# A graph kernel: in-degrees read from sorted destinations, and the fetch of edge rows moved beside the edge table's build

## The chip, the cores and the metric

The kernel runs on one core of a Trainium2 chip. The metric is the device time of one execution in microseconds; three runs of the kernel before gave 2987.64 to 2989.47, with a median of 2989.28. The program is written engine by engine (TensorE, VectorE, ScalarE, GpSimd, SyncE), with semaphores between them.

## The reference, cut to what matters

Four graph layers, each behind a layer normalization and added to its input, run over 3125 nodes with 16 features and 103,125 edges (50,000 in both directions and a loop at every node). The edges come sorted by destination: `dst` never falls.

```
edge_index = stack([src, dst])
x = x + gcn3(relu(layernorm(x)), edge_index, ...)         # layer 0: three convolutions, in-degree and loops in the norm
x = x + conv_mlp(relu(layernorm(x)), edge_index, ...)     # layer 1
x = x + plain(relu(layernorm(x)), src, dst)               # layer 2
x = x + edge_attention(relu(layernorm(x)), edge_attr_16, ..., src, dst)   # layer 3
```

Layer 0 needs each node's in-degree plus one, layers 2 and 3 the in-degree, and layer 3 the rows of edge attributes in the order in which it works: each node's edges in groups of four, the last group of a node filled up.

## The kernel before, in words

The kernel is a chain of stages, each a block in which every engine has its own list of instructions. A block ends when all five engines are through; then the next begins. In the order of time:

- `build_edges`, first block (lines 203 to 318), the preparation: the edges are cut into 403 groups of 256 and paired with strips of 16 destination columns (GpSimd fetches the groups' sources and destinations with ten indirect DMAs, lines 228 to 235). The dense edge table `edges` (128 partitions, 25 tiles, 3136 columns, bfloat16: one number for each pair of source and destination) is cleared half by GpSimd (line 236) and half by VectorE (line 289), and VectorE writes the 25 diagonals of the loops (line 298).
- `build_edges`, second block (lines 324 to 377), the fill: 600 pairs, in a loop of 15 turns of 40. VectorE makes one-hot matrices (`lo_hot`, line 333, once for five pairs; `q_hot`, line 337, twice a pair), TensorE multiplies them and adds the strip's old contents (lines 358 and 362), ScalarE writes the strip back (line 375). GpSimd and SyncE have nothing to do here.
- `degrees` (line 380): TensorE multiplies a row of ones with the whole table, which gives the column sums, turns them to one node per partition, and VectorE and ScalarE make the two inverse roots of the degrees.
- `edge_groups` (line 478): from the in-degrees VectorE and TensorE work out, with a histogram of 25 steps (lines 577 to 579 and 532), where each of the 128 x 220 groups of four edges starts (`start`, `q_run`). SyncE writes two lists to HBM and reads one back, shifted by one (line 612), for the marks of missing slots (lines 597 to 599).
- `layer0` (line 650): three sparse products with the table on TensorE (line 645), with small work between them. Beside it, GpSimd and SyncE run the loop of `Fetch` (line 435): GpSimd gathers edge rows with indirect DMAs, four to a turn and 128 rows in each, into two buffers in turn, and SyncE stores each turn to `edges_order`. A turn copies its four columns of indices first (line 451). 46 of the 56 turns lie in layer 0's block.
- `layer1_nodes` (line 812): the dense part of layer 1 in five rounds. The last ten turns of the fetch lie here, two in each round, queued in SyncE's list behind the round's own stores (line 852).
- `layer1_sum`, `layer1_post`, `layer2`, `attention`: not touched. `layer1_sum` is the first to read `edges_order`.

The order of the work on each engine is the order of the program text; nothing plans it.

Of the kernel before, what the change touches and what calls it, by code (L numbers as in the profile page):

```python
# [49 lines left out]
BANKS = 8  # L50

# [20 lines left out]
FETCH0 = GORDER // TURN // 2 - 5  # L72
# [3 lines left out]
assert GORDER >= GSTEPS and GSTEPS <= 256 and (2 * CHUNKS) * (COLS // (2 * CHUNKS)) == COLS  # L76
assert PAIR_TILES * P >= TURNS * BODY and QW <= 512 and 2 * HALFQ <= 512
# [28 lines left out]
def program(nc, io, out):  # L106
    with ExitStack() as ctx:
# [26 lines left out]
        with ExitStack() as graph:  # L134
# [5 lines left out]
            build_edges(nc, io, keep, d, sem)  # L140
            degrees(nc, io, keep, d, sem)
            with nc.sbuf_tensor("start", [P, GORDER], I32) as keep["start"]:
                with ExitStack() as fetching:
                    fetch = Fetch(nc, fetching, io, keep, d, sem)
# [9 lines left out]
def build_edges(nc, io, keep, d, sem):  # L154
# [6 lines left out]
    ident, ones, edges = keep["ident"], keep["ones"], keep["edges"]  # L161
    with ExitStack() as ctx:
        def sb(name, shape, dt=F32):
            return ctx.enter_context(nc.sbuf_tensor(name, shape, dt))

        loT = sb("loT", [P, PAIR_TILES * P, 2], BF16)
        qT = sb("qT", [P, 2, PAIR_TILES * P])
        lane = sb("lane", [P, P, 2 * HOTS], BF16)
        qcol = sb("qcol", [P, QW], BF16)
        strip = sb("strip", [1, (PAIR_TILES + 1) * P], I32)  # L170
        ident_b = sb("ident_b", [P, P], BF16)
        b_consts, b_cast, b_blank = sem("b_consts"), sem("b_cast"), sem("b_blank")
        b_loaded, b_pairs, b_gather, b_stripdma = sem("b_loaded"), sem("b_pairs"), sem("b_gather"), sem("b_stripdma")
        b_dve, b_pe, b_evac = sem("b_dve"), sem("b_pe"), sem("b_evac")
        with ExitStack() as prep:
            def tb(name, shape, dt=F32):
                return prep.enter_context(nc.sbuf_tensor(name, shape, dt))

            ends = tb("ends", [1, GROUPS], I32)
            laneI = tb("laneI", [P, P], I32)  # L180
            qcolI = tb("qcolI", [P, QW], I32)
            pairI = tb("pairI", [P, PAIR_TILES], I32)
            groupI = tb("groupI", [1, GROUPS], I32)
            groupF = tb("groupF", [1, GROUPS])
            cut = tb("cut", [1, GROUPS])
            pair = tb("pair", [P, PAIR_TILES])
            below = tb("below", [P, GROUPS])
            gidx = tb("gidx", [P, PAIR_TILES])
            gidxI = tb("gidxI", [P, PAIR_TILES], I32)
            first = tb("first", [P, PAIR_TILES])  # L190
            stripI = tb("stripI", [P, PAIR_TILES + 1], I32)
            turnI = tb("turnI", [P, PAIR_TILES], I32)
            own = tb("own", [P, PAIR_TILES])
            apart = tb("apart", [P, PAIR_TILES])
            middle = tb("middle", [P, 1])
            srcg = tb("srcg", [P, PAIR_TILES, GROUP], I32)
            dstg = tb("dstg", [P, PAIR_TILES, GROUP], I32)
            t1 = tb("t1", [P, PAIR_TILES, GROUP])
            t2 = tb("t2", [P, PAIR_TILES, GROUP])
            cuts = prep.enter_context(nc.psum_tensor("cuts", [P, GROUPS], F32))  # L200
            tr = prep.enter_context(nc.psum_tensor("tr", [P, PAIR_TILES, 4, P], F32))

            with nc.Block() as block:
                @block.sync
                def _(sp):

                    sp.dma_start(ends[:, :], io["group_ends"]).then_inc(b_loaded, 16)

                    sp.wait_ge(b_pairs, 1)
                    sp.dma_start(d["strip_of_pair"].rearrange("k p -> p k"), stripI[:, :],  # L210
                                 allow_slow_non_contiguous=True).then_inc(b_stripdma, 16)
                    sp.wait_ge(b_stripdma, 16)
                    sp.dma_start(strip[:, :], d["strip_of_pair"].rearrange("(a k) p -> a (k p)", a=1)
                                 ).then_inc(b_stripdma, 16)
                    sp.wait_ge(b_stripdma, 32)

                @block.gpsimd
                def _(pool):
                    nc.gpsimd.iota(laneI[:, :], [[1, P]], base=0, channel_multiplier=0)
                    nc.gpsimd.iota(qcolI[:, :], [[1, QW]], base=-HALFQ, channel_multiplier=0)  # L220
                    nc.gpsimd.iota(groupI[:, :], [[1, GROUPS]], base=1, channel_multiplier=0)
                    nc.gpsimd.iota(pairI[:, :], [[P, PAIR_TILES]], base=0, channel_multiplier=1)
                    nc.gpsimd.memset(ones[:, :], 1.0)
                    nc.gpsimd.memset(ident[:, :], 0.0).then_inc(b_consts, 1)
# [210 lines left out]
class Fetch:  # L435
# [36 lines left out]
    def wait_stored(self, sp, pairs):  # L472

        for v in range(2):
            sp.wait_ge(self.stored[v], 16 * pairs)
# [1570 lines left out]
```

## Time and profile before

| | us |
|---|---|
| median of three runs | 2989.28 |
| the profiled execution | 2990.51 |
| its span | 2988.8 |
| TensorE busy | 2360.6 (79%) |
| VectorE busy | 2194.0 (73%) |
| ScalarE busy | 1712.1 (57%) |
| GpSimd busy | 1430.7 (48%) |

The profile is of one execution. Its span goes from the first to the last instruction; the profiled execution's own time is a little longer. A row of the timeline gives the start and the length of an instruction, or of several like ones in a row (x5), and in brackets how long the engine idled before it and what ended that. PE is TensorE, DVE VectorE, ACT ScalarE, POOL GpSimd, SP SyncE; a q behind the name is the engine's queue of waits and DMA issues. L12 is line 12 of the kernel.

### The profile page before, as it was taken

To read this page: it belongs to the slowest core of one execution; us is meant where nothing else is said; L and a number is where in the kernel's file an instruction comes from. 1 tells how busy PE (TensorE), PEld (TensorE's weight loads), DVE (VectorE), ACT (ScalarE), POOL (GpSimd) and SP (SyncE) were. 2 spreads that over 40 slices of the span, in tenths; PEclk is the share of its full clock that TensorE was granted. 3 is DMA by queue.
4 is the path that set the end of the run, shared out by engine and by line. 5 is a ranking of instruction groups with operands and counts; after the bars stand their busy time and mean duration, and the time that the engine had idled before them with its cause. 6 is when DMAs were issued, how large, how long until landed. Compare 5 with 4: busy or idle time off the path is not lost. (4 is left out here: it accounts for less than half of the span.)

```text
span 2988.8 us, 38722 instructions
## 1 busy us (share of the span) xinstructions
PE 2360.6 (79%) x8098; PEld 1041.4 (35%) x8099; DVE 2194.0 (73%) x3661; ACT 1712.1 (57%) x6713; POOL 1430.7 (48%) x1220
## 2 busy tenths in 40 slices
PE   1888888677565999764889889998988998999860
PEld 1444444244343555331333333333333333333320
DVE  7999993322033555014999999999999999999966
ACT  0777772000011111106888888888888888888823
POOL 3000000476633000007777777777777777777503
PEclk9999998786766999875888877888778887778875
DMA  1000000222335444201222222222222222222213
GB/s 18 0 0 0 0 0 3 58 85 86 90 101 172 140 149 142 94 18 21 70 66 75 66 84 70 66 75 66 83 71 66 74 67 73 78 70 66 70 67 94
DMA packets 122372, 201.38 MB, mean 67 GB/s; under 512 B 55271, under 2 KB 76664, under 8 KB 116448
## 3 DMA queue, kind: packets, MB, share of 16 engines
q1 hardware_dynamic: 84320, 170.52, 16.4%
q0 software_dynamic: 38016, 30.45, 5.6%
q8 instruction: 15, 0.25, 0.0%
q14 instruction: 21, 0.17, 0.0%
HBM read 72.73 MB, written 128.17 MB: 67 GB/s over the span
## 5 line engine op out<-in xcount | busy, mean ns | idle before, releaser
L1481 POOL DMA_INDIRECT hs<-h_table,gix x880 | 1132.0, 1286 | 357.9 <-issue 249.0
L1574 ACT ACTIVATE e<-wps,hs 128x32 f32<-128x32 f32 x5632 | 1017.6, 435 | 184.0 <-PE wps L1505 142.9
L1505 PE MATMUL wps<-w_edge,ef 18*128 18x512 f32 x1760 | 632.4, 803 | 209.0 <-DVE e L1611 103.9
L1527 PE MATMUL slot_sums<-e,ident 128*128 128x512 f32 x1408 | 746.7, 679 | 9.4 <-DVE e L1676 7.0
L1527 PEld LDWEIGHTS slot_sums<-e,ident 128*128 128x128 f32 x1408 | 289.0, 216 | 488.1 <-issue 447.0
L1505 PEld LDWEIGHTS wps<-w_edge,ef 18*128 18x128 f32 x1760 | 177.5, 225 | 618.6 <-ACT e L1574 255.5
L358 PE MATMUL acc<-q_hot,lo_hot 128*128 128x400 bf16 x1200 | 305.6, 336 | 48.6 <-DVE q_hot L337 46.9
L375 ACT CAST edges<-acc 128x400 f32 x600 | 293.6, 492 | 58.4 <-PE acc L362 31.4
L1611 DVE TENSOR_TENSOR e<-wps,hs 128x2048 f32<-128x2048 f32 x132 | 301.6, 2285 | 23.9 <-PE wps L1505 23.4
L337 DVE TENSOR_SCALAR q_hot<-qcol,qT 128x400 bf16<-128x400 bf16 x1200 | 293.4, 316 | 9.3 <-PE acc L362 9.0
L456 POOL DMA_INDIRECT got<-in_edge_rows,ix x224 | 226.8, 1013 | 100.7 <-issue 53.5
L1584 ACT ACTIVATE e<-e 128x1024 f32<-128x1024 f32 x220 | 242.9, 1113 | 26.0 <-DVE e L1658 15.9
L1658 DVE TENSOR_TENSOR e<-e,shifts 128x1024 f32<-128x1024 f32 x220 | 256.6, 1216 | 0.0
L1676 DVE TENSOR_TENSOR e<-e 128x1024 f32<-128x1024 f32 x220 | 253.3, 1217 | 0.0
L1035 PE MATMUL acc<-edges,msg_parts 128*128 (+1 forms) x1050 | 210.1, 355 | 25.4 <-DMA msg_parts<-msg 25.4
L514 POOL IOTA q_laneI<- 128x256 int32 x1 | 0.3, 341 | 470.7 <-ACTq L511 470.7
L362 PE MATMUL acc<-edges,ident_b 128*128 x600 | 202.6, 338 | 17.1 <-ACT edges L375 17.0
L645 PE MATMUL acc<-edges,parts 128*128 x875 | 173.5, 363 | 48.2 <-DVE mean L769 21.1
L358 PEld LDWEIGHTS acc<-q_hot,lo_hot 128*128 128x128 bf16 x1200 | 130.1, 139 | 82.2 <-DVE q_hot L337 59.7
L1062 ACT COPY efT<-tr 128x512 f32<-128x512 f32 x56 | 32.8, 585 | 213.6 <-PE tr L1044 213.6
L1226 POOL MEMSET blank<- 1x512 f32 x1 | 0.5, 514 | 318.6 <-POOLq L1125 318.6
L1035 PEld LDWEIGHTS acc<-edges,msg_parts 128*128 128x128 bf16 x1050 | 103.3, 98 | 113.4 <-DMA msg_parts<-msg 25.8
(327 smaller groups left out, 2064.7 us busy)
## 6 DMA issues: line engine op xcount, KB each, us to landing
rows_state<-states SPq DMA_DIRECT2D x44, 1280.0 KB, 4.6
rows_shift<-shifts SPq DMA_DIRECT2D x44, 640.0 KB, 3.0
edges_order<-got SPq DMA_DIRECT2D x56, 256.0 KB, 2.6
got_order<-edges_order SPq DMA_DIRECT2D x56, 256.0 KB, 2.9
ef_order<-efT SPq DMA_DIRECT2D x56, 256.0 KB, 3.0
hs<-h_table,gix POOLq DMA_INDIRECT x880
ef<-ef_order SPq DMA_DIRECT2D x44, 320.0 KB, 2.9
msg<-m_parts SPq DMA_DIRECT2D x10, 480.0 KB, 4.7
```

Of the source, the lines that this page charges most:

```text
L337: ins = nc.vector.tensor_scalar(q_hot[:, k % HOTS, s, :], qcol[:, :], qT[:, s, at], None, ALU.is_equal)
L358: nc.tensor.matmul(total, lo_hot[:, k // HOTS % 2, :, k % HOTS * 2 + s], q_hot[:, k % HOTS, s, :], start=(s == 0), stop=False)
L375: nc.scalar.copy(edges[:, :, bass.ds(s16, W)], acc[:, k % BANKS, 0:QW].rearrange("p (t w) -> p t w", w=W)).then_inc(taken, 1)
L1035: ins = nc.tensor.matmul(acc[:, bass.ds(j - f * CHUNKS, 1), 0:CW], parts[:, f, k, a, :], edges[:, k, bass.ds((j - f * CHUNKS) * CW, CW)], ...
L1481: nc.gpsimd.indirect_dma_start(out=hs[u][:, s, :], out_offset=None, in_=d["h_table"], in_offset=bass.IndirectOffsetOnAxis(ap=gix[u][:, s:s ...
L1505: nc.tensor.matmul(wps[:, bank, :], ef[u][k:k + KM, g * P:(g + 1) * P], w[k:k + KM, :], start=True, stop=True).then_inc(a_mult, 1)
L1527: ins = nc.tensor.matmul(sums[:, g % 2, :], ident[:, :], e[u][:, g * SLOTS + c, :], start=(c == 0), stop=(c == SLOTS - 1))
L1574: ins = nc.scalar.mul(e[u][:, s, at], wps[:, bank, at], hs[u][:, s, f:f + 1])
L1584: nc.scalar.activation(e2, e2, ACT.Exp).then_inc(a_exp, 1)
L1611: nc.vector.tensor_tensor(e[u][:, s0:s1, :].rearrange("p s (i c) -> p (s i) c", c=2 * F), wps[:, 0:s1 - s0, :].rearrange("p s (i c) -> p ( ...
L1658: nc.vector.tensor_tensor(e2, e2, bc(shift(u, g), 1, SLOTS), ALU.subtract).then_inc(a_sub, 1)
L1676: ins = nc.vector.tensor_tensor(pair[:, :, 1, :], pair[:, :, 0, :], pair[:, :, 1, :], ALU.mult)
```

## The change

Two things change.

First, the in-degrees no longer come from the finished table. `degrees` is gone. Since `dst` is sorted, the rank of a node, the number of edges whose destination is smaller, gives the in-degree as the difference of two neighbours. The preparation (`prepare_pairs`) works out the ranks in two steps: ScalarE compares the last destinations of the 403 groups with each node (25 Sign passes, each of which also writes out its sum), GpSimd fetches with 25 indirect DMAs the group in which each node's first edge lies, and ScalarE compares those (25 more passes). TensorE shifts the ranks by one node with two small products, and VectorE subtracts. The input `x` is loaded here too.

Second, with the in-degrees known early, `edge_groups` moves ahead of the fill, and the whole fetch of edge rows moves into the fill's block (`fill_edges`). GpSimd's and SyncE's parts are written out, 56 turns each, with three buffers instead of two and with indices taken straight from `start`; layer 0 and the node stage have no fetch any more. The read-back for the missing slots moves to the head of the fill's SyncE list and to the end of its VectorE list. The two roots of the degrees are made in `edge_groups`.

With it go some moves. The preparation's working arrays borrow the last four tiles of the table, so these are cleared by GpSimd in `edge_groups`, and ScalarE writes their diagonals. Of the other 21 tiles GpSimd clears ten, now ahead of its gathers, and VectorE eleven. The comparisons of VectorE that find the groups write out their sums themselves, where each was followed by a reduction. The histogram's one-hot matrices use ten buffers instead of 25, with a wait on the product five steps back.

```diff
+LENT = 4
-            build_edges(nc, io, keep, d, sem)
-            degrees(nc, io, keep, d, sem)
...
-                    edge_groups(nc, io, keep, d, sem)
-                    layer0(nc, io, keep, d, sem, fetch)
-                    layer1_nodes(nc, io, keep, d, sem, fetch)
+                pairs = pair_tiles(nc, building)
+                prepare_pairs(nc, io, keep, d, sem, pairs)
+                edge_groups(nc, io, keep, d, sem, pairs)
+                fill_edges(nc, io, keep, d, sem, pairs, Fetch(nc, building, io, pairs, d, sem))
+            layer0(nc, io, keep, d, sem)
+            layer1_nodes(nc, io, keep, d, sem)
...
+def prepare_pairs(nc, io, keep, d, sem, pairs):
+    BLANK = TILES * 10 // 25
+    MORE = BLANK + TILES * 8 // 25
+    SET = 5
...
+            @block.gpsimd
...
+                nc.gpsimd.memset(edges[:, 0:BLANK, :].rearrange("p t c -> p (t c)").bitcast(I32), 0
+                                 ).then_inc(b_blank, 1)
+                pool.wait_ge(b_pairs, 1)
...
+                pool.wait_ge(b_groups, 1)
+                for t in range(TILES):
+                    r = t // SET
+                    if r >= 2 and t % SET == 0:
+                        pool.wait_ge(b_fine, (r - 1) * SET)
+                    nc.gpsimd.indirect_dma_start(
+                        out=rows[:, r % 2, t % SET, :], out_offset=None,
+                        in_=io["dst"].rearrange("(g e) -> g e", e=GROUP),
+                        in_offset=bass.IndirectOffsetOnAxis(ap=coarseI[:, t:t + 1], axis=0),
+                    ).then_inc(b_rows[r % 2], 16)
...
+            @block.scalar
+            def _(act):
+                act.wait_ge(b_node, 1)
+                act.wait_ge(b_last, 1)
+                for t in range(TILES):
+                    if t >= 2:
+                        act.wait_ge(b_coarse, t - 1)
+                    nc.scalar.activation(sign[:, t % 2, :], last[:, :], ACT.Sign, bias=half_less[:, t:t + 1],
+                                         accum_out=coarse[:, t:t + 1]).then_inc(b_coarse, 1)
+                act.wait_ge(b_coarse, TILES)
+                for t in range(TILES):
+                    r = t // SET
+                    if t % SET == 0:
+                        act.wait_ge(b_rows[r % 2], 16 * SET * (r // 2 + 1))
+                    if t >= 2:
+                        act.wait_ge(b_fine, t - 1)
+                    nc.scalar.activation(sign[:, t % 2, 0:GROUP], rows[:, r % 2, t % SET, :], ACT.Sign,
+                                         bias=half_less[:, t:t + 1], accum_out=fine[:, t:t + 1]).then_inc(b_fine, 1)
...
+                dve.wait_ge(b_fine, TILES)
+                v.then(nc.vector.tensor_scalar(fine[:, :], fine[:, :], -0.5, 0.5 * GROUP, ALU.mult, ALU.add))
+                nc.vector.scalar_tensor_tensor(rank[:, 0:TILES], coarse[:, :], float(GROUP), fine[:, :],
+                                               ALU.mult, ALU.add).then_inc(b_rank, 1)
+                dve.wait_ge(b_rank, 1)
+                dve.wait_ge(b_after, 1)
+                v.then(nc.vector.tensor_tensor(indeg[:, :], after[:, :], rank[:, 0:TILES], ALU.subtract))
...
+def fill_edges(nc, io, keep, d, sem, pairs, fetch):
...
+            @block.sync
+            def _(sp):
+                sp.dma_start(following[:, :], d["start_wide"][1:GTOTAL + 1].rearrange("(p g) -> p g", p=P)
+                             ).then_inc(q_short, 16)
+                for turn in range(fetch.TURNS):
+                    fetch.store(sp, turn)
+                fetch.wait_stored(sp)
+
+            @block.gpsimd
+            def _(pool):
+                for turn in range(fetch.TURNS):
+                    fetch.gather(pool, turn)
...
+                v = Line(dve, q_missing)
+                dve.wait_ge(q_short, 16)
+                v.then(nc.vector.tensor_tensor(following[:, :], following[:, :], run[:, 1, :], ALU.subtract))
+                for c in range(1, SLOTS):
+                    v.then(nc.vector.tensor_scalar(missing[:, 0:GSTEPS, c], following[:, :], float(c), None, ALU.is_le))
                 dve.wait_ge(taken, RUNS + TURNS * BODY)
...
-def degrees(nc, io, keep, d, sem):
...
 class Fetch:
...
+    TURNS = GORDER // TURN
+    ROOMS = 3
...
+    def gather(self, pool, turn):
+        v, n = turn % self.ROOMS, turn // self.ROOMS
+        if n:
+            pool.wait_ge(self.stored[v], 16 * n)
+        for g in range(turn * TURN, (turn + 1) * TURN):
+            self.nc.gpsimd.indirect_dma_start(
+                out=self.got[v][:, g % TURN, :], out_offset=None, in_=self.edge_rows,
+                in_offset=bass.IndirectOffsetOnAxis(ap=self.start[:, g:g + 1], axis=0)).then_inc(self.gathered[v], 16)
+
+    def store(self, sp, turn):
+        v, n = turn % self.ROOMS, turn // self.ROOMS
+        sp.wait_ge(self.gathered[v], 16 * TURN * (n + 1))
+        sp.dma_start(self.edges_order[turn * P:(turn + 1) * P, :],
                      self.got[v][:, :, :].rearrange("p g n -> p (g n)")).then_inc(self.stored[v], 16)
...
 def edge_groups(nc, io, keep, d, sem, pairs):
...
+                nc.gpsimd.memset(edges[:, TILES - LENT:TILES, :].rearrange("p t c -> p (t c)").bitcast(I32), 0
+                                 ).then_inc(q_blank, 1)
...
+                    at = t % (2 * SET)
+                    if t >= 2 * SET and t % SET == 0:
+                        dve.wait_ge(q_hist, t - SET)
...
+                v.add(nc.vector.reciprocal(deg[:, 0, :], raw[:, 0, :]))
+                v.add(nc.vector.reciprocal(deg[:, 2, :], raw[:, 1, :]))
...
-                dve.wait_ge(q_out, 96)
-                v.then(nc.vector.tensor_tensor(following[:, :], following[:, :], run[:, 1, :], ALU.subtract))
...
+            @block.scalar
+            def _(act):
+                act.wait_ge(q_raw, 1)
+                nc.scalar.activation(raw[:, :, :], raw[:, :, :], ACT.Sqrt).then_inc(q_sqrt, 1)
+                act.wait_ge(q_blank, 1)
+                for t in range(TILES - LENT, TILES):
+                    w = min(P, COLS - t * P)
+                    ins = nc.scalar.copy(edges[:, t, t * P:t * P + w], ident[:, 0:w])
...
-                with sp.Fori(0, FETCH0) as i:
-                    for v in range(2):
-                        fetch.store(sp, i, v)
                 sp.wait_ge(c_w, 16 * 12)
-                fetch.wait_stored(sp, FETCH0)
```

## Rows read from the trace of the kernel before

**Rows 1.** Timeline, layer 0's end (start us, us, engine, line, operation, idle before).

```profile
824.13 0.94 POOL L456 DMA_INDIRECT got<-in_edge_rows,ix  x1 [0.30 <-issue]
...
831.30 0.57 DVE L619 TENSOR_REDUCE mean<-x_sb 128x25 f32<-128x400 f32 x1 [43.57 <-PEq L679]
```

**Rows 2.** VectorE's timeline: fill's last, groups' first, layer 0's first instruction.

```profile
469.08 0.37 DVE L344 TENSOR_TENSOR edges<-edges 128x400 bf16 x1 [2.73 <-issue]
...
516.63 0.35 DVE L542 TENSOR_SCALAR ng<-indeg 128x25 f32<-128x25 f32 x1 [0.55 <-PEq L394]
...
551.21 2.73 DVE L763 MEMSET parts<- 128x3200 uint32 x1 [1.52 <-DVEq L511]
```

**Rows 3.** Timeline of the edge groups: a small product, the read-back, the marks.

```profile
518.49 0.60 PE L529 MATMUL q_small<-ng,ones 128*128 128x25 f32 x2
...
545.94 0.35 SPq L612 DMA_DIRECT2D q_following<-start_wide  x1
...
548.39 1.30 DVE L599 TENSOR_SCALAR missing<-q_following 128x220 bf16<-128x220 f32 x3
```

**Rows 4.** Waits of VectorE in the fill (us in total, times, longest us).

```profile
DVE lo_hot L333 <- PE acc L362: 15.0, 29, 0.7
DVE q_hot L337 <- PE acc L362: 9.0, 15, 0.6
```

**Rows 5.** Groups by line, fill (busy us, mean ns | idle us, releasers).

```profile
L375 ACT CAST edges<-acc 128x400 f32 x600 | 293.6, 492 | 58.4 <-PE acc L362 31.4 <-issue 0.3
L337 DVE TENSOR_SCALAR q_hot<-qcol,qT 128x400 bf16<-128x400 bf16 x1200 | 293.4, 316 | 9.3 <-PE acc L362 9.0
...
L333 DVE TENSOR_TENSOR lo_hot<-lane,loT 128x1280 bf16<-128x1280 bf16 x120 | 98.4, 820 | 15.7 <-PE acc L362 15.0 <-PEq L348 0.6
```

**Rows 6.** Timeline of the preparation: GpSimd's mask and clearing, VectorE's last instruction.

```profile
2.54 0.85 POOL L226 TENSOR_SCALAR_AFFINE_SELECT ident<-ident 128x128 f32<-128x128 f32 x1 [0.16 <-POOL ident L224]
...
29.98 15.88 POOL L236 MEMSET edges<- 128x18912 int32 x1
...
65.56 0.43 DVE L318 CAST loT<-tr 128x256 bf16<-128x256 f32 x1
```

**Rows 7.** Timeline of VectorE and GpSimd: gathers beside VectorE's instructions, three places.

```profile
836.27 5.09 DVE L933 TENSOR_TENSOR edges<-edges,ident 128x128 bf16<-128x128 bf16 x25
836.47 0.94 POOL L456 DMA_INDIRECT got<-in_edge_rows,ix  x1 [0.30 <-issue]
...
838.44 3.77 POOL L456 DMA_INDIRECT got<-in_edge_rows,ix  x1 [0.81 <-POOL ix L451]
...
859.00 0.83 DVE L943 TENSOR_SCALAR m<-m 128x1280 f32<-128x1280 f32 x1
...
879.52 0.98 POOL L456 DMA_INDIRECT got<-in_edge_rows,ix  x1 [0.81 <-POOL ix L451]
879.53 0.84 DVE L943 TENSOR_SCALAR m<-m 128x1280 f32<-128x1280 f32 x1
...
1413.96 5.76 DVE L1676 TENSOR_TENSOR e<-e 128x1024 f32<-128x1024 f32 x5
...
1416.30 1.96 POOL L1481 DMA_INDIRECT hs<-h_table,gix  x1 [0.30 <-issue]
```

**Rows 8.** DMA issues by line (count, KB each, median us from issue to landing).

```profile
msg<-m_parts SPq DMA_DIRECT2D x10, 480.0 KB, 4.7
...
got<-in_edge_rows,ix POOLq DMA_INDIRECT x224, 2.6
```

**Rows 9.** Timeline of GpSimd in layer 0: the index copies that open two turns.

```profile
568.33 0.19 POOL L451 COPY ix<-start 128x4 int32 x1
...
574.05 0.19 POOL L451 COPY ix<-start 128x4 int32 x1
```

**Rows 10.** Timeline of SyncE: the last message stores, the next stage's first loads.

```profile
948.02 1.29 SPq L849 DMA_DIRECT2D msg<-m_parts  x2
...
955.86 0.80 SPq L994 DMA_DIRECT2D msg_parts<-msg  x2
```

More of the change, by code:

```diff
@@ L71 @@
 BIG = 1e30
-FETCH0 = GORDER // TURN // 2 - 5
 FAR = 1 << 20
@@ L151, in program, with pair_tiles, sb @@
         attention(nc, io, keep, d, sem, out)
-def build_edges(nc, io, keep, d, sem):
-    ident, ones, edges = keep["ident"], keep["ones"], keep["edges"]
+def pair_tiles(nc, ctx):
+    def sb(name, shape, dt=F32):
+        return ctx.enter_context(nc.sbuf_tensor(name, shape, dt))
+    return {
+        "loT": sb("loT", [P, PAIR_TILES * P, 2], BF16),
+        "qT": sb("qT", [P, 2, PAIR_TILES * P]),
+        "lane": sb("lane", [P, P, 2 * HOTS], BF16),
+        "qcol": sb("qcol", [P, QW], BF16),
+        "strip": sb("strip", [1, (PAIR_TILES + 1) * P], I32),
+        "ident_b": sb("ident_b", [P, P], BF16),
+        "start": sb("start", [P, GORDER], I32),
+        "run": sb("q_run", [P, 2, GSTEPS]),
+        "following": sb("q_following", [P, GSTEPS]),
+    }
@@ L162, in build_edges @@
+def fill_edges(nc, io, keep, d, sem, pairs, fetch):
+    edges, missing = keep["edges"], keep["missing"]
+    loT, qT, lane, qcol, strip, ident_b = (pairs[n] for n in ("loT", "qT", "lane", "qcol", "strip", "ident_b"))
+    run, following = pairs["run"], pairs["following"]
     with ExitStack() as ctx:
@@ L487, in edge_groups @@
+def edge_groups(nc, io, keep, d, sem, pairs):
+    ones, indeg, deg, missing = keep["ones"], keep["indeg"], keep["deg"], keep["missing"]
+    start, run, edges, ident = pairs["start"], pairs["run"], keep["edges"], keep["ident"]
+    SET = 5
     with ExitStack() as ctx:
@@ L508, in edge_groups @@
         offs = ctx.enter_context(nc.psum_tensor("q_offs", [P, 2], F32))
-        q_const, q_dve, q_ng, q_small, q_hot, q_hist, q_tot, q_offs, q_done, q_out = (
-            sem("q_" + n) for n in "const dve ng small hot hist tot offs done out".split())
+        q_const, q_dve, q_ng, q_small, q_hot, q_hist, q_tot, q_offs, q_done, q_out, q_raw, q_sqrt, q_blank, q_loops = (
+            sem("q_" + n) for n in "const dve ng small hot hist tot offs done out raw sqrt blank loops".split())
         with nc.Block() as block:
@@ L690, in _ @@
                                  ).then_inc(c_w, 16)
-                with sp.Fori(0, FETCH0) as i:
-                    for v in range(2):
-                        fetch.store(sp, i, v)
                 sp.wait_ge(c_w, 16 * 12)
-                fetch.wait_stored(sp, FETCH0)
-            @block.gpsimd
-            def _(pool):
-                for v in range(2):
-                    fetch.gather(pool, 0, v)
-                with pool.Fori(1, FETCH0) as i:
-                    for v in range(2):
-                        fetch.gather_again(pool, i, v)
             @block.scalar
@@ L850, in _ @@
                                      parts[:, :, :, f * P:(f + 1) * P]).then_inc(n_dm, 16)
-                    for v in range(2):
-                        fetch.store(sp, FETCH0 + c, v)
                 sp.wait_ge(n_dh, 16 * ROUNDS)
                 sp.wait_ge(n_dm, 32 * ROUNDS)
-                fetch.wait_stored(sp, fetch.PAIRS)
-            @block.gpsimd
-            def _(pool):
-                for c in range(ROUNDS):
-                    for v in range(2):
-                        fetch.gather_again(pool, FETCH0 + c, v)
             @block.tensor
```

435 lines of the change are left out of this document (199 added, 236 removed).

## The prediction

> **What bounds the kernel now.** The busy shares and the forty slices of the page come first: no engine is the bound over the whole span, and what comes behind the convolution's node stage, two thirds of it, is untouched by the diff. So I read the stages in front of that one by one: the timeline where a stage ends, then VectorE's waits and the groups by line in the fill loop. The reader is to see four things. Ahead of the normalization that opens the node stage VectorE idles 43.57 us, from 787.73 to 831.30, and no data is late: GpSimd issues gathers of edge rows until 825.07, and a stage ends only when all engines have [rows 1]. From the fill's last VectorE instruction (ends 469.45) to layer 0's first (551.21) the degree pass and the edge groups take 81.8 us [rows 2]. The edge groups end with a read-back that SyncE issues at 545.94 and with some 1.7 us of VectorE behind it [rows 3]. And in the fill loop VectorE sets the pace: it waits for TensorE 44 times, 24 us in sum [rows 4], and its two groups fill the rest [rows 5].
>
> **The change, part by part.** The sum is made against the profiled execution, 2990.5 us (span 2988.8), which is 1.2 above the median of the runs, 2989.3.
>
> *Behind the fill.* The degree pass goes and the groups move ahead of the fill. Of the 81.8 us one change of stage stays, 1.5 as ahead of layer 0's first instruction [rows 2]: -80.3.
>
> *Groups ahead of the fill.* They took from 516.08 (the first row less its 0.55 of idle time) to 545.94, when the read-back starts: 29.9 us [rows 2, 3]. The read-back and its four instructions go into the fill's block. New in VectorE's line are two small scalings and two reciprocals, at 0.2 to 0.35 each (the groups' first instruction has 0.35): 1.0. GpSimd's clearing of the four lent tiles, 15.88 x 4/12 = 5.3 us by its row [rows 6], and ScalarE's four diagonal copies lie beside VectorE's 75 histogram instructions, which touch neither; without that cover they would cost about 7. Sum: +30.9.
>
> *Preparation.* It ended with VectorE at 65.99 [rows 6]. VectorE's own chain gets shorter: it waited for GpSimd's clearing until 45.86, and that clearing is now ten tiles and lies ahead of the gathers. Late next is a chain on GpSimd. Its mask started at 2.54; with one more numbering, two fills and two masks ahead the clearing starts at about 4.4 and takes 15.88 x 10/12 = 13.2, to 17.6. Ten gathers at 1.25 (0.94, and 0.30 of idle time [rows 7]) end at 30.1, and 25 gathers of destination rows behind them at 61.4. Some are held up by VectorE's diagonal copies and conversions, which lay between 45.86 and the transposes' end at 65.99 and now run in those 31 us. The hold-up is between 0 and 15; I take 5, as long instructions let a gather through at their end (below). The last rows land 2.6 us after their issue [rows 8], at 68.1; five Sign passes of ScalarE on the last set, between 0.49, as its fill copies [rows 5], and 0.8 for the sum that each also writes out, make 3; three VectorE instructions at 0.2 and two small products at 0.60 [rows 3] make 1.8, and 0.6 goes to the semaphores: 73.5, with 67 and 82 as ends. The 25 Sign passes over the group ends, 20 us at 0.8, lie beside the clearing and the ten gathers. Sum: +7.5.
>
> *Fetch beside the fill.* Before, a turn of four gathers took 5.72 (568.33 to 574.05), and each began with a copy of its indices [rows 9]. Written out, a turn is 4 x 1.25 and a semaphore, 5.1; 56 turns are 286 us. VectorE's instructions hold a gather up. In a row of five products of two SBUF tensors, some 1.14 us apart, a gather that came 0.07 after the third began took 1.96 and not 0.94: it got in where the third ended [rows 7]. In the fill a gather then waits for the rest of one running instruction, 0.12 on the mean in a q_hot (293.4/1200 = 0.24) and 0.4 in a lo_hot (0.82), so 0.18 over both; 224 x 0.18 = 40. The fetch takes 326 of the fill's 403 us (65.99 to 469.45) and is hidden, with 77 to spare. Its 56 stores wait on SyncE, which has nothing else there. The other way round a gather costs VectorE little: a scaling that started 0.01 after a gather took 0.84, and 0.83 without one [rows 7]. I take 0.02 x 224 = 4; the ends are 0 and, if a gather shut VectorE out for all of its 0.94, 210.
>
> The Trainium skill's SBUF — State Buffer, section Who interferes with whom, says that of a VectorE instruction in a two-port mode and a GpSimd instruction the one that starts first has the shared ports for its whole length, and the other blocks. The gather behind the product agrees with it, the scaling behind a gather (0.84, not 1.7) does not: by the rule the fill would be up to 210 us longer, by the row 4.
>
> *End of the fill.* The read-back's four instructions stand behind the loop, 1.7 us [rows 3], and ScalarE's last copies still run then: +0.6 (0 to 1.7).
>
> *Layer 0.* Without the fetch only the change of stage, 0.6, is left behind 787.73; layer 0's weights were loaded long before: -43.0.
>
> *Node stage.* The last two stores of edge rows leave SyncE's queue. Of the two message stores issued from 948.02 on, 0.65 apart, the second lands 4.7 after its issue, at 953.4; with 0.5 for the change of stage the next load comes at 953.9 and not at 955.86 [rows 8, 10]: -2.0.
>
> Sum: -80.3 + 30.9 + 7.5 + 4 + 0.6 - 43.0 - 2.0 = -82.3, that is 2908.2 for such an execution and 2907 for a median.
>
> **Rivals.** *The fetch starves and outlasts the fill* (the other side). VectorE's instructions in the fill are short and follow each other without a gap. In the one such row with gathers beside it, 25 products 0.20 apart, a gather issued at 838.44 ended 0.85 after the row did (841.36), so it lost some fourteen boundaries; one issued at 836.47 in the same row took its 0.94 [rows 7]. If in the fill a gather gets in only where VectorE waits for TensorE, 44 do [rows 4], and 180 follow at 5.1/4 = 1.28 each: +230, 3137. If one gets in at each of the 120 lo_hot too, 60 are left: +77, 2984. It decides where fewer than 160 get in within the fill (64 left x 1.28 = 82), a mean of 2.5 us a gather; to be hidden needs 1.8. Against it: beside VectorE's products of 1 us a gather came in at the first boundary.
>
> The Trainium skill's SBUF — State Buffer, section Summary: rules for kernel authors, advises against hiding a GpSimd-issued transfer under VectorE in its fast modes, because its descriptors starve there. By that rule this rival's time comes true; the row at 838.44 is on its side and the one at 836.47 is not.
>
> *Gathers hold VectorE up.* At 0.94 each the fill takes 210 more, less the 24 that it waits anyway: 3090. At 0.1 to 0.3 each it is 22 to 67, 2926 to 2970. The scaling at 879.53 speaks against both; for them speaks only that no q_hot is in the trace beside a gather.
>
> *The stage's end does not move:* something else than the fetch holds layer 0's end. Then only some 39 us go, 2950. Against it: GpSimd and SyncE do nothing else there.
>
> **How the numbers follow.** Hidden fetch, 2907: 0.64, with a range of its own of 2896 to 2922 (preparation 67 to 82, VectorE held up by 0 to 9). Fetch late with fewer than 64 gathers left, up to 2985: 0.07. Starved beyond that: 0.15. VectorE held up by 0.1 to 0.3 a gather: 0.08; by 0.94: 0.03. Stage's end: 0.03. A measurement of this kernel tells about 6 us (0.2%) from no change. Faster is 0.64 + 0.07 + 0.08 + 0.03 less 0.02 at the border, 0.80; same 0.02; slower 0.15 + 0.03 = 0.18. The range from 2890 to 2990 leaves out the starved cases and VectorE held up by 0.94.
>
> **What would show it.** Right: a fill of 403 to 412 us with q_hot still at 316 ns mean, gathers there of 1.1 to 1.2 us, and GpSimd's last gather of edge rows well ahead of the fill's end; a preparation whose last VectorE instruction, behind the product of the ranks, ends between 67 and 82; layer 0 followed by the node stage within 1 us. Wrong: gathers in the fill over 1.8 us from start to start, GpSimd as the engine that the change of stage behind the fill waits for, or q_hot longer or further apart.

## The result

The kernel after takes 2911.71 us, median of 8 runs (2909.17 to 2916.22), against 2988.46 (2984.14 to 2989.60) for the kernel before on the same chip: a ratio of 0.9745, 95% interval 0.9734 to 0.9756. Predicted were 2907 and a range of 2890 to 2990. The profiled execution took 2910.14 us (span 2908.4), 80.4 less than that of before; the prediction had 82.3. The sum came out, but not all of its terms. Stage by stage, from the same instructions in both traces (us):

| Term of the prediction | predicted | measured | how it is read |
|---|---|---|---|
| Behind the fill | -80.3 | -80.7 | 81.8 from the fill's last VectorE instruction to layer 0's first [rows 2]; now 518.10 to 519.13 |
| Groups ahead of the fill | +30.9 | +35.0 | 83.14 to 118.76, less the 0.64 that stood there before |
| Preparation | +7.5 | +17.2 | its end, 65.99 [rows 6] to 83.14 |
| Fill with its read-back | +4.6 | -3.5 | 66.63 to 469.45 = 402.8; 118.76 to 518.10 = 399.3 |
| Layer 0 | -43.0 | -43.5 | 551.21 to 831.30 [rows 1, 2]; 519.13 to 755.73 |
| Node stage | -2.0 | -6.7 | 831.30 to 955.94; 755.73 to 873.68 |
| Behind it | 0 | +1.9 | the rest of the span, 2032.86 and 2034.72 |
| Sum | -82.3 | -80.4 | |

The stages' ends in the timeline of after (columns as in [rows 1]):

```profile
415.29 0.95 POOL L524 DMA_INDIRECT got<-in_edge_rows,start  x1 [0.30 <-issue]
...
517.73 0.37 DVE L470 TENSOR_TENSOR edges<-edges 128x400 bf16 x1 [1.16 <-issue]
...
519.13 2.73 DVE L831 MEMSET parts<- 128x3200 uint32 x1 [1.03 <-PEq L432]
...
755.73 0.57 DVE L699 TENSOR_REDUCE mean<-x_sb 128x25 f32<-128x400 f32 x1 [0.55 <-PEq L759]
```

GpSimd's last gather of edge rows ends at 416.2, 102 us ahead of the fill's end. Layer 0 starts 1.03 behind the fill, and the node stage's normalization 0.55 behind layer 0, where 43.57 of idle time stood [rows 1].

The preparation and the start of the groups in the same view:

```profile
3.57 13.36 DVE L334 CAST own<-turnI 128x5 f32<-128x5 int32 x1
3.67 13.23 POOL L265 MEMSET edges<- 128x15760 int32 x1
...
27.42 1.11 POOL L270 DMA_INDIRECT edges<-in_src,gidxI  x1 [10.51 <-DVE first L365]
...
81.35 0.18 DVE L405 TENSOR_SCALAR fine<-fine 128x25 f32<-128x25 f32 x1 [16.11 <-ACT sign L322]
...
82.96 0.18 DVE L410 TENSOR_TENSOR indeg<-after,rank 128x25 f32<-128x25 f32 x1 [1.21 <-PE after L302]
...
85.01 5.36 POOL L587 MEMSET edges<- 128x6304 int32 x1
85.03 5.38 DVE L615 TENSOR_SCALAR raw<-indeg 128x25 f32<-128x25 f32 x1
```

Two VectorE instructions on a handful of numbers take as long as GpSimd's clearing beside them: a cast of five columns 13.36 us, a scaling of 25 columns 5.38. GpSimd's clearing ends at 16.90, near the 17.6 of the prediction, but the gathers start at 27.42, since their row numbers come from VectorE's line, and that stood still.

The fill, groups by line and VectorE's waits, after (columns as in [rows 5] and [rows 4]):

```profile
L501 ACT CAST edges<-acc 128x400 f32 x600 | 295.4, 492 | 129.6 <-PE acc L488 105.2
L458 DVE TENSOR_SCALAR q_hot<-qcol,qT 128x400 bf16<-128x400 bf16 x1200 | 304.5, 325 | 1.0 <-PE acc L488 0.9
L524 POOL DMA_INDIRECT got<-in_edge_rows,start x224 | 229.2, 1023 | 96.7 <-issue 68.0 <-POOLq L575 28.7
```

```profile
DVE lo_hot L454 <- PE acc L488: 8.7, 19, 1.1
DVE q_hot L458 <- PE acc L488: 0.9, 3, 0.4
```

The gathers take 1.02 us and follow each other at 1.33. q_hot got longer, 325 ns instead of 316 [rows 5], but VectorE's waits for TensorE fell from 24.0 us [rows 4] to 9.6. Why they were there is in two lines of before that the prediction had not read, one of ScalarE's groups and one of TensorE's waits in the fill:

```profile
L375 ACT ACT_TABLE_LOAD x15 | 19.2, 1283 | 96.6 <-PE acc L362 96.6
```

```profile
PE acc L362 <- ACT edges L375: 17.0, 15, 1.2
```

ScalarE loads its function table in every turn of the fill's loop, 15 times, and 15 times TensorE waits for it. In after the rank's Sign passes and the root of the degrees use ScalarE ahead of the loop, and the fill has no such load.

### The profile page after: what moved, and what is told of

It reads as the page before. It is cut to its first block and busy times, and to the rows that moved or that the text cites. A ratio compares the mean times of both kernels' runs of the same rounds, so it can differ in the third digit from the quotient of the medians.

```text
span 2908.4 us, 37722 instructions
## 1 busy us (share of the span) xinstructions
PE 2312.1 (79%) x7879; PEld 1011.7 (35%) x7880; DVE 2212.4 (76%) x3656; ACT 1727.4 (59%) x6803; POOL 1450.4 (50%) x1195
## 3 DMA queue, kind: packets, MB, share of 16 engines
q14 instruction: 123, 1.01, 0.1%
## 5 line engine op out<-in xcount | busy, mean ns | idle before, releaser
L1564 PE MATMUL wps<-w_edge,ef 18*128 18x512 f32 x1760 | 622.9, 787 | 219.0 <-DVE e L1670 104.0
L458 DVE TENSOR_SCALAR q_hot<-qcol,qT 128x400 bf16<-128x400 bf16 x1200 | 304.5, 325 | 1.0 <-PE acc L488 0.9
L524 POOL DMA_INDIRECT got<-in_edge_rows,start x224 | 229.2, 1023 | 96.7 <-issue 68.0
L780 ACT ACTIVATE agg<-acc 48x448 f32<-48x448 f32 (+1 forms) x21 | 11.3, 539 | 207.8 <-PE acc L725 207.8
```

The costliest lines, as they stand in the source:

```text
L458: ins = nc.vector.tensor_scalar(q_hot[:, k % HOTS, s, :], qcol[:, :], qT[:, s, at], None, ALU.is_equal)
L1564: nc.tensor.matmul(wps[:, bank, :], ef[u][k:k + KM, g * P:(g + 1) * P], w[k:k + KM, :], start=True, stop=True).then_inc(a_mult, 1)
```

## The experiments

Their stages, in us of the profiled execution. "To the fill" runs from the preparation's end to VectorE's first instruction in the fill, "fill" from that to VectorE's last one there, "layer 0" and "node stage" between the instructions named in the table above. The kernel after stands in the first row; e3, e5 and e8 ran once, so their traces are read and their times are not compared.

| Kernel | preparation ends | to the fill | fill | layer 0 | node stage | time | ratio to before, 95% interval |
|---|---|---|---|---|---|---|---|
| after | 83.14 | 35.62 | 399.34 | 236.6 | 117.9 | 2911.71 | 0.9745 (0.9734 to 0.9756) |
| e1_table_ahead | 66.20 | 0.63 | 386.43 | 280.1 | 124.6 | 2973.39 | 0.994 (0.9923 to 0.9956) |
| e2_vector_clears | 70.08 | 35.87 | 400.46 | 236.0 | 117.8 | 2897.90 | 0.9693 (0.9677 to 0.9709) |
| e3_pieces | 85.66 | 35.61 | 401.58 | 236.4 | 117.9 | 2914.58 | one run |
| e4_fetch_in_layer0 | 83.25 | 35.73 | 387.56 | 299.4 | 123.3 | 2965.61 | 0.9917 (0.990 to 0.9933) |
| e5_pieces_gap | 75.93 | 35.65 | 399.23 | 237.1 | 123.2 | 2908.61 | one run |
| e6_no_gpsimd_clearing | 70.00 | 30.93 | 400.11 | 237.0 | 118.1 | 2893.83 | 0.9688 (0.9673 to 0.9702) |
| e7_shared_clearing | 66.96 | 31.16 | 400.79 | 237.5 | 118.2 | 2890.74 | 0.9672 (0.9659 to 0.9685) |
| e8_one_wait_a_group | 85.50 | 35.80 | 392.39 | 237.2 | 123.3 | 2911.24 | one run |
| e9_together | 66.66 | 30.94 | 392.77 | 236.2 | 117.7 | 2885.96 | 0.9663 (0.9649 to 0.9677) |

**e1, the table ahead of the loop, in the kernel before.**

```diff
...
+                @block.scalar
+                def _(act):
+                    act.wait_ge(b_consts, 1)
+                    nc.scalar.copy(ahead[:, :], ones[:, 0:1]).then_inc(b_evac, 1)
+                    act.wait_ge(b_evac, 1)
```

> The kernel before, with one copy of a column by ScalarE in the preparation, so that its function table is there ahead of the fill loop. In the trace of before the loop holds 15 table loads of 1.28 us, one a turn, and 15 waits of TensorE for ScalarE, 17.0 us in sum; the trace of after has none in the loop. Theory: each load stands in ScalarE's line, TensorE waits for the eviction behind it and VectorE for TensorE (24 us in 44 waits). Without them the fill, 402.8 us from VectorE's first instruction to its last, comes to 380 to 388, and the profiled execution from 2990.5 to some 2968 to 2976. Rival: ScalarE's 600 copies of 0.49 us (294 us) leave it room for the loads, and VectorE's 24 us come from its double buffers; then the fill stays within 3 us of 402.8 and the time within 0.1%.

VectorE's waits in the fill:

```profile
DVE lo_hot L340 <- PE acc L369: 11.5, 29, 0.6
...
DVE q_hot L344 <- PE acc L369: 0.4, 1, 0.4
```

The 15 loads are gone, the 24.0 us of waits are 11.9, the fill is 386.4 and not 402.8, and the time 16 us less. So the loads cost the kernel before 16.4 us, 1.1 each. The rival falls. The change took the loads away too, which the prediction doesn't have.

**e2, VectorE clears what GpSimd cleared in the preparation.**

```diff
-    BLANK = TILES * 10 // 25
+    BLANK = 0
...
-                nc.gpsimd.memset(edges[:, 0:BLANK, :].rearrange("p t c -> p (t c)").bitcast(I32), 0
-                                 ).then_inc(b_blank, 1)
...
-                dve.wait_ge(b_blank, 1)
```

> The kernel after, with the ten tiles that GpSimd clears at the start of the preparation cleared by VectorE instead (8 tiles ahead of the group numbers, 13 behind them). In the trace of after a cast of 128x5 by VectorE takes 13.36 us while GpSimd's clearing of 13.23 runs, and the ten gathers start at 27.42. Theory: GpSimd's clearing holds VectorE's instruction for its whole length. Then the cast takes 0.17, the ten gathers start at about 14.2, the preparation ends at 69 to 72 instead of 83.1, and the time falls by 11 to 14 us against the after, to some 2898 (0.970 of before). Rival 1: the cast waits for something else that ends at that moment (the load of the group ends, or constants); then it stays long and the preparation ends at 80 or later, time 2908 to 2912. Rival 2: the clearing in VectorE's line (13 us more there) takes the place of the hold: the end of its conversions, 60.2, would go to 60 to 63 and leave the end at 83 only if it is the bound, which the Sign passes that end at 81.3 speak against.

```profile
3.57 0.18 DVE L332 CAST own<-turnI 128x5 f32<-128x5 int32 x1
...
14.24 1.10 POOL L268 DMA_INDIRECT edges<-in_src,gidxI  x1 [10.51 <-DVE first L363]
```

The timeline shows the cast at 0.18 and the gathers at 14.24, and the preparation ends 13.1 us earlier. So the hold is what delayed the gathers; rival 1 falls. Of rival 2 a little shows: VectorE's line now ends last, its last copy of a transpose at 68.82 with no idle time behind it, while ScalarE's last Sign pass ended at 67.03.

**e3, the clearing in ten pieces.**

```diff
-                nc.gpsimd.memset(edges[:, 0:BLANK, :].rearrange("p t c -> p (t c)").bitcast(I32), 0
-                                 ).then_inc(b_blank, 1)
+                for t in range(BLANK):
+                    ins = nc.gpsimd.memset(edges[:, t, :].bitcast(I32), 0)
+                ins.then_inc(b_blank, 1)
```

> The kernel after, with GpSimd's first clearing (13.23 us) cut into ten pieces of 1.32 us. Theory (the hold lasts as long as the one GpSimd instruction): VectorE's cast takes 1.4 us at most, its next instructions get in between pieces, each held by at most one piece; the chain of some fifteen small instructions ahead of the ten gathers then ends between 17 and 27, and the preparation between 73 and 82. Rival (VectorE is out until GpSimd's clearing is done as a whole): the cast still ends at about 17 and the preparation at 83.

```profile
3.57 13.71 DVE L335 CAST own<-turnI 128x5 f32<-128x5 int32 x1
3.67 13.58 POOL L266 MEMSET edges<- 128x1576 int32 x10
...
46.19 2.92 DVE L383 CAST edges<-ident 128x128 bf16<-128x128 f32 x21
46.36 3.62 POOL L281 DMA_INDIRECT rank_rows<-in_dst,coarseI  x1 [0.30 <-issue]
```

My theory fell: the cast did not come in at the end of a piece, but was held over all ten, which follow each other without a gap. The rival came true. The other direction is in the same timeline: a gather that began 0.17 after the first of 21 copies by VectorE took 3.62 and ended 0.87 after the last of them (49.11). In e8, whose edit lies elsewhere, a gather at the same place took 3.62 too; in after, e4 and e5 one took 0.94 to 1.01. So it starves in two of the five traces where one began there, and in these two the preparation ends some 2.5 later than in after (85.66 and 85.50); what decides is open.

**e5, the same pieces, each waiting for the one ahead.**

```diff
-                nc.gpsimd.memset(edges[:, 0:BLANK, :].rearrange("p t c -> p (t c)").bitcast(I32), 0
-                                 ).then_inc(b_blank, 1)
+                for t in range(BLANK):
+                    nc.gpsimd.memset(edges[:, t, :].bitcast(I32), 0).then_inc(b_blank, 1)
+                    pool.wait_ge(b_blank, t + 1)
...
-                dve.wait_ge(b_blank, 1)
+                dve.wait_ge(b_blank, BLANK)
```

> The kernel after, with GpSimd's first clearing in ten pieces of 1.36 us as before, but each piece now waits for the one ahead of it, which leaves GpSimd idle between them (0.16 us where such a wait stands in the trace). With pieces back to back VectorE's cast was held 13.71 us, over all ten. Theory A (VectorE is held only until GpSimd stops for a moment): the cast takes 1.5 us at most, its followers get in at gaps, the ten gathers start between 18 and 26 instead of 27.4, and the preparation ends between 74 and 82. Theory B (VectorE is held as long as GpSimd has any of this clearing to do): the cast ends with the tenth piece, at 18 to 20, and the preparation at 84 to 87.

```profile
3.57 1.54 DVE L335 CAST own<-turnI 128x5 f32<-128x5 int32 x1
3.67 15.49 POOL L266 MEMSET edges<- 128x1576 int32 x10
5.14 1.44 DVE L336 CAST pair<-pairI 128x5 f32<-128x5 int32 x1
6.61 0.17 DVE L337 SCALAR_TENSOR_TENSOR pair<-own,pair 128x5 f32<-128x5 f32 x1
...
8.27 1.54 DVE L342 TENSOR_SCALAR ends<-ends 1x403 int32<-1x403 int32 x1
9.84 0.57 DVE L344 TENSOR_TENSOR cut<-ends,groupI 1x403 f32<-1x403 int32 x1
...
13.99 0.64 DVE L349 TENSOR_SCALAR_CACHE_REDUCE below<-cuts,pair 128x403 bf16<-128x403 f32 x1
...
17.33 0.15 DVE L353 TENSOR_SCALAR middle<-middle 128x1 f32<-128x1 f32 x1
...
17.75 1.43 DVE L355 CAST gidxI<-gidx 128x5 int32<-128x5 f32 x1
17.83 1.35 DVE L356 TENSOR_TENSOR first<-pair,gidx 128x5 f32<-128x5 f32 x1
```

Taken one by one, a piece is 1.41 long. In e3 the pieces start 1.35 apart, each before the one ahead is through; here each starts 0.06 after the one ahead has ended. Four pieces, those in whose time VectorE's casts and scalings of 400 columns and more came in, took 1.51 to 1.97. So a recorded pause of 0.06 us lets VectorE in, one instruction a pause: theory A. The rows also tell which are held: casts and scalings of one SBUF tensor with more than one column wait for a pause. The first two instructions on two tensors (0.17, 0.57, as in e2), the comparison that reads PSUM (0.64) and a scaling of one column (0.15, as in e2) run beside the clearing at their own length. The subtraction at 17.83, right behind a held cast, ends together with it; whether it was held itself the row doesn't tell.

The Trainium skill's SBUF — State Buffer, section Who interferes with whom, says that casts and scalings in a two-port mode contend with GpSimd, that a product of two tensors has no such mode, and that whichever starts first keeps the shared ports for its whole length. The traces agree on casts, scalings and the instructions on two tensors, but for the scaling of one column, which was not held. On who starts first they don't bear it out: the cast is recorded 0.10 ahead of the clearing (3.57 and 3.67) and was held all the same. On the length they go further, as ten instructions without a pause held the cast like one (13.71 us).

**e4, the written-out fetch in layer 0.** Moved whole, with two rooms.

```diff
...
-                fill_edges(nc, io, keep, d, sem, pairs, Fetch(nc, building, io, pairs, d, sem))
-            layer0(nc, io, keep, d, sem)
...
+                    fill_edges(nc, io, keep, d, sem, pairs)
+                with ExitStack() as fetching:
+                    layer0(nc, io, keep, d, sem, Fetch(nc, fetching, io, pairs, d, sem))
...
-    ROOMS = 3
+    ROOMS = 2
```

> The kernel after, with the written-out fetch moved whole from the fill to layer 0 (two rooms instead of three, as SBUF there holds no third). Theory: the place is what pays. Layer 0 needs 236.6 us of its own; 56 turns of 5.1 us and a tail are 290, at 5.7 a turn 325, so layer 0 grows by 53 to 90 us; the fill, without gathers, comes from 399.3 to 385 to 390, since 224 gathers cost VectorE about 11 us there (q_hot 325 ns instead of 316); in sum 2940 to 2985. Rival 1: the written-out code alone pays, and the fetch hides beside layer 0 nearly as well: within 10 us of 2910. Rival 2: the gathers cost the fill nothing, and it stays at 397 to 400.

GpSimd's group in layer 0, by line:

```profile
L519 POOL DMA_INDIRECT got<-in_edge_rows,start x224 | 219.6, 980 | 487.4 <-POOLq L434 417.0 <-issue 69.4 <-DMA edges_order<-got 0.9
```

GpSimd waits 0.9 us for a room, so two rooms don't slow it; the 224 gathers take 290 us, and layer 0 grows by 62.8. The fill without gathers takes 387.6, 11.8 less than with them: 0.053 us a gather. (Five more traces with after's loop have fills of 399.2 to 401.6, so it could be up to 14.0.) So by the trace the place pays 62.8 less 11.8, 51 us; the times differ by 53.9, with 5.4 more in the node stage, of which more below. Beside layer 0 the written-out code still outlasts the stage. Both rivals fall.

**e6, no clearing by GpSimd at all.** e2, with ScalarE clearing the lent tiles in the groups.

```diff
-                nc.gpsimd.memset(edges[:, TILES - LENT:TILES, :].rearrange("p t c -> p (t c)").bitcast(I32), 0
-                                 ).then_inc(q_blank, 1)
+                nc.scalar.activation(edges[:, TILES - LENT:TILES, :].rearrange("p t c -> p (t c)").bitcast(F32),
+                                     ones[:, 0:1].broadcast_to([P, LENT * (COLS + W) // 2]), ACT.Copy, scale=0.0
+                                     ).then_inc(q_blank, 1)
```

> The kernel with VectorE clearing in the preparation (2897.9, 0.9693 of before), and in the groups the four lent tiles cleared by ScalarE instead of GpSimd. In the trace there VectorE's scaling of 128x25 takes 5.37 us beside GpSimd's 5.36. Theory: GpSimd's clearing holds it; with ScalarE's the scaling takes 0.18, the groups (35.6 us from the preparation's end to the fill) become 30.3, and the time 2892.5, 0.9675. Rival: a long write of any engine into this table holds VectorE; then the scaling stays at 5 us or more and the time at 2897 to 2900.

```profile
71.88 0.17 DVE L610 TENSOR_SCALAR raw<-indeg 128x25 f32<-128x25 f32 x1
...
72.44 5.44 ACT L671 ACTIVATE edges<-ones 128x6304 f32<-128x6304 f32 x1
...
74.62 0.18 DVE L627 TENSOR_SCALAR q_hi<-gend 128x25 f32<-128x25 f32 x1
74.83 0.18 DVE L629 CAST q_hiI<-q_hi 128x25 int32<-128x25 f32 x1
```

The scaling takes 0.17 and the groups 30.9, 4.9 less than in e2. It ended before ScalarE's clearing of the same tiles began, so it is no test of the rival. The casts and scalings of the same size that lie beside that clearing are: they take 0.18. ScalarE's clearing holds none of them, and the rival falls.

**e7, the clearing shared.**

```diff
-    MORE = BLANK + TILES * 8 // 25
...
+    MORE = TILES * 5 // 25
+    ACTS = TILES * 7 // 25
...
-                pool.wait_ge(b_pairs, 1)
+                pool.wait_ge(b_blank, 1)
...
+                nc.scalar.activation(edges[:, TILES - LENT - ACTS:TILES - LENT, :].rearrange("p t c -> p (t c)").bitcast(F32),
+                                     ones[:, 0:1].broadcast_to([P, ACTS * (COLS + W) // 2]), ACT.Copy, scale=0.0
+                                     ).then_inc(b_cleared, 1)
                 act.wait_ge(b_coarse, TILES)
...
-                v.add(nc.vector.tensor_copy(gidxI[:, :], gidx[:, :]))
+                nc.vector.tensor_copy(gidxI[:, :], gidx[:, :]).then_inc(b_blank, 1)
...
-                v.add(nc.vector.memset(edges[:, MORE:TILES - LENT, :], 0.0))
+                v.add(nc.vector.memset(edges[:, MORE:TILES - LENT - ACTS, :], 0.0))
...
```

> As the kernel without GpSimd's clearing, and three more edits in the preparation: the ten gathers wait for the group numbers alone (1.6 us earlier), VectorE clears 5 tiles ahead of the rank's group numbers instead of 8, and ScalarE clears 7 tiles between its two rows of Sign passes, since VectorE's own line had become the bound there (its copies of the transposes end at 68.8 without idle time, one instruction ahead of the rank). Theory: GpSimd's gathers are the bound again, 35 at 1.25 us from 12.6 on and 4 to 5 of hold-up, the preparation ends at 66 to 68, 2 to 4 us earlier; time 2889 to 2891, 0.9665. Rival: ScalarE's clearing delays its Sign passes on the first set of rows and with them the gathers that need the room; then 2892 to 2896.

The preparation ends at 66.96, as expected; the time's interval lies below that of after and overlaps e6's, so that by the times the gain on e6 isn't shown.

**e8, one wait a group.**

```diff
-        q_hot = sb("q_hot", [P, HOTS, 2, QW], BF16)
+        q_hot = sb("q_hot", [P, 2 * HOTS, 2, QW], BF16)
...
-                        dve.wait_ge(multiplied, i * BODY + (BODY + k + 1 - HOTS))
                         if k % HOTS == 0:
+                            dve.wait_ge(multiplied, i * BODY + (BODY + k - HOTS))
...
```

> The kernel after, with a second set of q_hot tiles, so that VectorE waits for TensorE once ahead of each group of ten q_hot and one lo_hot (120 waits) instead of once ahead of every two q_hot (600). In the fill of after 224 gathers took 1023 ns on the mean, 151 of them the 0.95 that they take alone, beside q_hot of some 0.24 that follow each other. Theory (a gather gets in where VectorE stops at a wait, however short): without the 600 waits a gather is held until the end of a group, 1.5 us on the mean and up to 3; some 120 to 130 come in within the fill, the rest follow at 1.25 each, and the fill's stage grows by 100 to 140 us, to 3010 to 3050. Rival (it gets in at most ends of an instruction, wait or not): the gathers stay at 1.0 to 1.2 us, GpSimd's last one ends about 100 us ahead of the fill's end, and the time is 2905 to 2920.

```profile
L458 DVE TENSOR_SCALAR q_hot<-qcol,qT 128x400 bf16<-128x400 bf16 x1200 | 308.4, 331 | 0.0
...
L524 POOL DMA_INDIRECT got<-in_edge_rows,start x224 | 230.6, 1030 | 96.9 <-issue 68.0 <-POOLq L575 28.9
```

```profile
DVE lo_hot L454 <- PE acc L488: 1.1, 3, 0.6
```

After e5 I held that a gather, too, needs a pause. It does not: with the waits between the q_hot gone the gathers take 1.03, as before. They get in while instructions follow each other at once; whether between two of them or beside one, the trace doesn't tell. The fill is 7 us shorter, and VectorE's waits for TensorE in it are 1.1 instead of 9.6. The profiled execution is no shorter than that of after, as the preparation ends 2.4 later (the gather named at e3) and the node stage takes 5.3 more, neither of which the edit touches.

**e9, e7 and e8 in one.**

> The kernel with the shared clearing and that with a second set of q_hot tiles in one. The first ends its preparation at 66.96 instead of 83.14 and its groups take 31.2 instead of 35.6; the second took 392.4 us for the fill where after took 399.3, since VectorE no longer waits for TensorE there (13 us of waits became 5). If the two gains are independent: 2890.7 less 7, some 2884 (0.965). Rival: with VectorE's waits gone the fill is held by TensorE or ScalarE, whose evictions come at the same times as before, and the gain of 7 was GpSimd's gathers falling otherwise; then the fill stays at 397 to 401 and the time at 2889 to 2892.

The preparation of the one and the fill of the other stand together, 66.66 and 392.8. So the fill's gain holds a second time, and the rival falls. At 2885.96 the kernel beats before and after: its interval ends at 0.9677, that of after starts at 0.9734. It overlaps e7's, so that what the second set of tiles adds is shown by the fill in the traces, and not by the times.

## Why the prediction held, and which of its steps did not

- **Behind the fill, layer 0.** Right: -80.7 and -43.5, the two largest terms, within 0.5 of what their rows gave.
- **Fetch beside the fill.** Right that it is hidden: 297 us from its first gather (119.07) to its last's end, against the 326 worked out, mostly since a gather is held 0.08 us and not 0.18. The rival that lets the gathers starve did not come true in the fill, not even without VectorE's waits between the q_hot (e8). What a gather costs VectorE was mis-sized: 0.053 us and not 0.02, 11.8 and not 4 (e4). By the rule of the Trainium skill's SBUF — State Buffer, section Who interferes with whom, it would have been up to 210; the measurement is far nearer to the row. (The product that the prediction set beside that rule has no two-port mode, as said at e5, so its gather is no instance of the rule as told there.) The advice of the Trainium skill's SBUF — State Buffer, section Summary: rules for kernel authors, not to hide a GpSimd-issued transfer under VectorE's fast modes does not hold for this fill, by e4 and e8.
- **The fill itself.** The step that failed is that it would only gain length. The prediction's "it waits for TensorE 44 times, 24 us in sum" was read to the first releaser and no further; TensorE for its part waited behind ScalarE's table loads, which made the fill 16.4 us longer (e1). With 11.8 for the gathers and 1.1 that is left (387.56 in e4 less 386.43 in e1) the fill is 3.5 shorter, where 4.6 longer was predicted. The 1.1 isn't the read-back, which had 0.6: at the last `lo_hot`, ahead of the read-back's instructions, e4 is 1.05 behind e1 already, 0.8 of it from the third on. What makes that is open.
- **Preparation.** The step that failed is the start of the chain on GpSimd, set at the end of the clearing, 17.6, because "VectorE's own chain gets shorter". The gathers started at 27.42: the clearing moved ahead of them lay in VectorE's way, and their row numbers came from there, which cost 13 us (e2). The chain itself was sized well, 55.7 from its first gather to the end (27.42 to 83.14) against 55.9 (17.6 to 73.5). The end, 83.1, lies just outside the step's own 67 to 82.
- **Groups.** 30.9 was right for the code without GpSimd's clearing (e6: 30.3 with the 0.64 off). The clearing was set at nothing, "beside VectorE's 75 histogram instructions, which touch neither", but it lay beside one scaling and cost about 5. What it touches was asked of the data alone. The rule of the Trainium skill's SBUF — State Buffer, section Who interferes with whom, which the prediction weighed for the gathers, was not asked here, where by the rows it fits: the clearing starts at 85.01, the scaling at 85.03.
- **Node stage.** Of the -6.7 the two stores that left the queue give 1.4 (from VectorE's last m_parts, ending at 947.99 and 867.17, to the next stage). The rest goes with TensorE's granted clock, in the second slice of 20 us above all. Windows of before, after and e5 (start and end, length, busy us of PE, of TensorE's weight loads, of DVE, ACT and POOL, the clock as a share of 2.4 GHz, DMA share, GB/s):

```profile
851.30:871.30 20.00, 16.04 (x48) 10.55 (x47) 8.40 (x8) 3.90 (x6) 0.00 (x0) 0.74 0.31 81
```

```profile
775.70:795.70 20.00, 15.44 (x57) 11.08 (x58) 8.40 (x8) 4.45 (x7) 0.00 (x0) 0.91 0.36 94
```

```profile
768.90:788.90 20.00, 16.03 (x48) 10.55 (x47) 8.40 (x8) 3.91 (x6) 0.00 (x0) 0.74 0.33 81
```

e5 has after's node stage to the letter, and before's clock and, but for the 1.4, its length (123.2 and 124.6). In the slice ahead TensorE was busy much alike in the three, 12.5, 12.5 and 12.8 of 20 us, at 0.54, 0.57 and 0.53. 0.91 and 0.74 both lie between the two levels, 2.4 and 1.2 GHz: in after the higher one held for more of the slice. Of the nine traces with the change six have 0.91 in this slice and a node stage of 117.7 to 118.2, and three (e4, e5, e8) 0.74 and 123.2 to 123.3. So these 5 us come with the clock, and not with the change; what made the clock differ is open.
- **Behind it.** Set at nothing, and 1.9 longer. It isn't noise: the stretch takes 2032.9 in before and e1, and 2034.3 to 2034.8 in all traces with the change. Where it comes from is open.

So the median was met by misses that cancel: 9.7 in the preparation, 4.1 in the groups and 1.9 behind against 8.1 in the fill, 4.7 in the node stage, and 0.9 in the rest. That it lies within 5 us is luck; that some 80 us go is not, for the two largest terms and the hidden fetch came as worked out. The signs that the prediction set for itself say the same: the last gather far ahead of the fill's end and the node stage within 1 us of layer 0 came true, while the fill (399.3, not 403 to 412) and the preparation's end (83.1) missed, and q_hot got longer, which it had named as a sign of being wrong.

## What to carry to other kernels

Ask of each long GpSimd write what VectorE does meanwhile, however small: a five-column cast stood for 13 us. Move such a write to an engine whose writes held nobody (ScalarE in e6), or to where VectorE has nothing of that kind, and look for it in the trace as an instruction on few numbers with a long duration. Follow a wait of the busiest engine to its second releaser, and see that no table load of ScalarE stands in a loop: one instruction ahead of it was worth 16 us. When a sum comes out, compare its terms too.

## What the runs showed of the hardware

- GpSimd's clearing held VectorE's casts and scalings of more than one column for as long as the clearing went on without a pause, over one instruction or ten (13.36 and 13.71 us); a recorded pause of 0.06 us let one in. ScalarE's clearing held none (0.18 beside 5.44).
- GpSimd's gathers did not need a pause of VectorE in the fill: 224 of them took 1.02 to 1.03 us on the mean beside the q_hot. Elsewhere one can starve: 3.62 us beside 21 copies, in two of the five traces where one began 0.15 to 0.18 behind the first.
- VectorE's own clearing holds no gather (0.94 to 0.95 beside it in e2), but the profile shows idle time ahead of it, put down to issue, in proportion to its size: 2.57 us ahead of 12608 words, 0.93 ahead of 4728, 4.22 ahead of 20488, 0.20 ns a word each time. I read it as part of the clearing, 1.04 ns a word in all; that was not tested.
